# Edge passes of a graph network: a step as a pair of edge tiles with a window of 128 nodes

## The chip, the core and the metric

One core of one Trainium2 chip runs the whole network in one launch. Its engines work side by side and wait for each other by semaphores: PE (TensorE, matrix products), DVE (VectorE), ACT (ScalarE), POOL (GpSimd, which also issues indirect DMAs, the gathers of table rows), and SP, which issues the other DMAs. 16 DMA engines move the data. The metric is the device time in microseconds; lower is better. Before the change it is 3438.61 us, the median of three runs (3434.36 to 3441.44).

## The reference, cut to what matters

A graph has 3125 nodes with 256 numbers each and 50,000 edges. Each edge has a source, a destination and 384 numbers of its own. The edges are sorted by destination, and the destinations crowd at the low node numbers:

```
dst = minimum((3125 * uniform(50000) ** 2.0).astype(int32), 49999);  edges sorted by dst
e   = einsum('ehd,ehd->eh', q[src], k[dst]) * scale        # first layer: 4 heads of 64
ex  = exp(e - segment_max(e, dst)[dst]);  sa = ex / segment_sum(ex, dst)[dst]
agg = segment_sum(sa[:, :, None] * v[src], dst)
...
msg = (edge_attr @ W_edge.T + b_edge) * (x @ W_node.T + b_node)[src]   # second layer
agg = segment_sum(msg, dst)
```

Around these lie layer norms, a global attention mix with a gate, a mixture of eight dense experts, a spline layer, a hyperbolic attention and a top-1 mixture of experts, which the change leaves as they are but for addresses.

## The kernel before

The edges lie in tiles of 128 (396 tiles, with padding), the nodes in 25 tiles of 128. Three passes walk over the edges: `edge_scores` (L432), `attention_sums` (L932) and `edge_convolution` (L1579). One step of a pass handles G = 2 neighbouring edge tiles against one node tile. It makes a 0/1 matrix that says which edge belongs to which node (a one-hot) and lets PE multiply with it: in the scores to spread the node's keys over its edges, in the other two to add the edges' rows up for their nodes.

Since edges are sorted, a node tile needs a run of edge tiles. `constants` (L241) works the list of steps out on the chip: for every node tile its first and last edge tile, from these the number of steps, a running sum, and then a list with one word for each step, node tile in the high bits and first edge tile in the low nine (L358 to L368, in ten pieces of 512 words). A pair of edge tiles that two node tiles share comes twice, and each node tile's run is rounded up to whole pairs. All engines read the words of this list during the passes (`step_at`, L398: a register load, then a shift and a mask).

The scores pass takes eight steps a round. ACT copies the sources of the step (`sources`, L509), POOL gathers two rows of 128 x 512 (queries and values, L565), PE spreads the node numbers and makes the keys of each edge (L589, L597), DVE makes the one-hot, multiplies, reduces and adds into the table of scores (L680 to L701), and SP stores the values (L492). Between the steps PE also does parts of the global attention. PE waits at the start for the key table in SBUF (`k_loaded`; loaded by SP at L473, ahead of the weights and of the steps' list), and SP's loop of stores begins after some fifteen small loads.

`largest_scores` (L730) takes the maximum per node by scans on DVE. In the attention pass ACT makes the one-hot from a row of node numbers (`m.node_no`), DVE multiplies values by weights and adds PE's result into `m.sums` (L1030), 260 columns. `gated_mix` (L1075) then runs on PE, ACT and DVE; POOL has nothing in it, and its results go into the memory of `m.rows` (L1200). `node_layers` (L1214) reads `m.sums`.

In the convolution SP loads the edges' numbers, PE projects them (six products, L1689) two steps ahead, POOL gathers the nodes' rows (L1630), and DVE does the rest in this order: `message(u + 1)`, then `keep(u)`. `message` makes the one-hot (L1647), adds the bias (L1651) and multiplies (L1656); `keep` waits for PE's sum and adds it to `m.sums` (L1663):

```
def keep(r, u):
    t, i = step_at(dve, m, r * UN + u)
    dve.wait_ge(multiplied, r * UN + (u + 1 + UN))
    dve.wait_ge(kept, r * UN + (u + UN))
    at = m.sums[:, bass.ds(t, 1), 0:F]
    nc.vector.tensor_tensor(at, at, acc(u).unsqueeze(1), ALU.add).then_inc(kept, 1)
```

## Time and profile before

| what | value |
|---|---|
| median of three runs | 3438.61 us (3434.36 to 3441.44) |
| the profiled execution | 3435.62 us, its span 3433.9 us |
| mean granted clock of TensorE | 0.933 of full speed |
| busy share of the span | PE 84%, DVE 61%, POOL 34%, ACT 33% |
| moved by DMA | 477.37 MB, mean 139 GB/s |

The page gives the busy time of each engine over the whole span. A busy PE is not PE at its peak, and an average over stages says little about any one of them, so the stretches of the stages are read one by one. In a timeline line stand the start, the duration, the engine, the line of the kernel, the operation and its tiles, and in brackets how long the engine stood idle before and what ended that. An engine's name with a q (DVEq) is its sequencer, which loads words into registers and works out addresses. In a grouped line stand the busy time and the mean duration behind the bar, then the idle time just before.

### The profile page before, as it was taken

Reading aid. Unit: us, or ns where it says so; the run is one execution under the profiler, and the core shown is the slowest. Engines: PE = TensorE matmul, PEld = TensorE weight load, DVE = VectorE, ACT = ScalarE, POOL = GpSimd, SP = SyncE. Lnnn points to the kernel's source line nnn. Section 1 sums busy time; section 2 is a strip of 40 time slices with the busy share of each in tenths; the row PEclk is TensorE's granted clock in tenths of the full one; section 3 lists DMA queues with packets and bytes.
Section 4 is the critical chain, followed back from the end, with each engine's and each line's share of the span. In section 5 each row is a group of like instructions: output and inputs, shape, how many; then the busy total and the mean of one; then the engine's idle time right before and its main releaser. Section 6 shows DMA issues by size and latency. Waiting matters only on the chain. (4 is left out here: it accounts for less than half of the span.)

```text
span 3433.9 us, 59296 instructions
## 1 busy us (share of the span) xinstructions
PE 2895.3 (84%) x12458; PEld 2235.0 (65%) x12459; DVE 2102.7 (61%) x4025; ACT 1132.8 (33%) x2517; POOL 1157.0 (34%) x1264
## 2 busy tenths in 40 slices
PE   3856777757999699999987999999989995659788
PEld 2734444434555477777766888888877884546687
DVE  7457777768994635435224666666669985875511
ACT  0011212017984243333420000000018975646312
POOL 3066777751221100000005555555530005740033
PEclk9988899778999799999998999999999998989989
DMA  1398999976771100000006666666640113013344
GB/s 50 131 319 278 307 315 315 310 216 199 227 227 56 63 1 8 1 8 8 1 13 209 190 190 190 189 189 190 191 128 24 47 46 140 1 79 116 108 147 136
DMA packets 259676, 477.37 MB, mean 139 GB/s; under 512 B 31340, under 2 KB 148020, under 8 KB 258156
## 3 DMA queue, kind: packets, MB, share of 16 engines
q1 hardware_dynamic: 198510, 282.91, 25.7%
q0 software_dynamic: 61056, 193.06, 18.8%
q8 instruction: 62, 1.02, 0.1%
q14 instruction: 48, 0.39, 0.0%
HBM read 376.68 MB, written 100.16 MB: 139 GB/s over the span
## 5 line engine op out<-in xcount | busy, mean ns | idle before, releaser
L1689 PE MATMUL bank<-conv_w,conv_eT 128*128 128x256 f32 x2520 | 578.2, 379 | 0.0
L1630 POOL DMA_INDIRECT conv_h<-table_h,conv_ix x424 | 415.9, 981 | 324.1 <-ACT conv_ix L1619 240.2
L1689 PEld LDWEIGHTS bank<-conv_w,conv_eT 128*128 128x128 f32 x2520 | 479.3, 190 | 64.6
L565 POOL DMA_INDIRECT x<-table_qv,scores_ix x324 | 306.4, 946 | 263.2 <-ACT scores_ix L513 178.0
L597 PE MATMUL bank<-scores_k,scores_hotT 128*128 x864 | 283.7, 459 | 84.6 <-issue 65.7
L1422 ACT ACTIVATE area<-bank,nodes_bi,nodes_sc 128x320 f32<-128x320 f32 x320 | 197.5, 617 | 373.8 <-PE bank L1339 373.8
L1570 DVE SCALAR_TENSOR_TENSOR x<-bank,nodes_w,x 128x256 f32<-128x256 f32 x200 | 96.6, 484 | 319.6 <-PE bank L1348 319.5
L1619 ACT ACTIVATE conv_ix<-src 128x2 int32 x212 | 43.2, 204 | 709.3 <-DVE conv_msg L1656 694.1
L597 PEld LDWEIGHTS bank<-scores_k,scores_hotT 128*128 128x128 f32 x864 | 176.0, 223 | 150.9 <-issue 128.7
L1070 PE MATMUL bank<-attend_pv,rows 128*128 128x260 f32 x864 | 237.5, 404 | 25.8 <-POOL attend_pv L1004 23.8
L513 ACT ACTIVATE scores_ix<-src 128x2 int32 x216 | 43.9, 203 | 550.2 <-DVE scores_qk L687 468.6
L1070 PEld LDWEIGHTS bank<-attend_pv,rows 128*128 128x128 f32 x864 | 148.6, 191 | 114.6 <-issue 59.5
L1696 PE MATMUL bank<-conv_msg,conv_hot 128*128 128x256 f32 x848 | 217.6, 379 | 2.0 <-DVE conv_msg L1656 2.0
L1339 PE MATMUL bank<-xT,nodes_W 128*128 128x320 f32 x640 | 185.5, 444 | 0.0
L1348 PE MATMUL bank<-nodes_W,area 128*128 128x256 f32 x800 | 183.5, 384 | 0.9 <-DVE x L1570 0.9
L1339 PE MATMUL bank<-area,nodes_W 128*128 128x320 f32 x640 | 178.8, 432 | 0.0
L1696 PEld LDWEIGHTS bank<-conv_msg,conv_hot 128*128 128x128 f32 x848 | 161.3, 190 | 24.0 <-issue 2.4
L964 ACT ACTIVATE attend_far<-area,attend_minus 128x128 f32 x432 | 171.1, 397 | 16.8 <-ACT rows L970 3.1
L1663 DVE TENSOR_TENSOR sums<-sums,bank 128x256 f32 x212 | 89.3, 421 | 139.7 <-PE bank L1696 139.7
L1348 PEld LDWEIGHTS bank<-nodes_W,area 128*128 128x128 f32 x800 | 142.9, 190 | 39.2 <-issue 15.8
L1647 DVE TENSOR_TENSOR conv_hot<-area,dst 128x256 f32 x212 | 90.1, 425 | 122.6 <-issue 122.3
L1656 DVE TENSOR_TENSOR conv_msg<-conv_be,conv_h 128x512 f32<-128x512 f32 x212 | 146.7, 692 | 25.8 <-DVE conv_be L1651 22.1
(451 smaller groups left out, 5270.9 us busy)
## 6 DMA issues: line engine op xcount, KB each, us to landing
conv_eT<-in_edges SPq DMA_DIRECT2D x212, 384.0 KB, 3.3
attend_v<-edge_v SPq DMA_DIRECT2D x216, 256.0 KB, 3.0
edge_v<-x SPq DMA_DIRECT2D x162, 256.0 KB, 4.7
edge_v<-scores_qv SPq DMA_DIRECT2D x54, 256.0 KB, 4.6
hidden_rows<-top_wide SPq DMA_DIRECT2D x25, 512.0 KB, 3.2
projected<-spline_hst SPq DMA_DIRECT2D x10, 960.0 KB, 4.5
ball_hT<-projected SPq DMA_DIRECT2D x5, 1920.0 KB, 18.2
top_wd<-in_top_wd SPq DMA_DIRECT2D x8, 1024.0 KB, 13.9
```

The source lines that it names most:

```text
L565: nc.gpsimd.indirect_dma_start(out=qv(u)[:, g - u * G, :], out_offset=None, in_=m.d_qv, in_offset=bass.IndirectOffsetOnAxis(ap=ix[:, g:g + ...
L597: mm = nc.tensor.matmul(banks[u % UN][:, g * F:(g + 1) * F], hotT[:, u % UN, g * P:(g + 1) * P], k[:, bass.ds(t, 1), :].rearrange("p t f - ...
L964: nc.scalar.activation(far[:, u, g * P:(g + 1) * P], m.node_no[:, bass.ds(t * P, P)], ACT.Abs, bias=minus[:, bass.ds(i + g, 1)]).then_inc( ...
L1070: mm = nc.tensor.matmul(banks[u][:, 0:WIDE], hot[:, u, g * P:(g + 1) * P], pv[:, u, g], start=g == 0, stop=g == G - 1)
L1339: mm = nc.tensor.matmul(banks[k % HIDS][:, 0:CW], W[:, e, layer, f, o * P:(o + 1) * P], cols, start=f == 0, stop=f == FT - 1)
L1348: mm = nc.tensor.matmul(banks[HIDS + k % OUTS][:, 0:F], h2[:, f, u * P:(u + 1) * P], W[:, e, 2, f], start=f == 0, stop=f == FT - 1)
L1422: nc.scalar.activation((h1, h2)[layer][:, o, hf * CW:(hf + 1) * CW], banks[n % HIDS][:, 0:CW], ACT.Relu, scale=sc[:, layer, e, o:o + 1], b ...
L1570: nc.vector.scalar_tensor_tensor(xt, banks[HIDS + k % OUTS][:, 0:F], w[:, x * U + u, e:e + 1], xt, ALU.mult, ALU.add).then_inc(summed, 1)
L1630: nc.gpsimd.indirect_dma_start(out=h[:, u, g, :], out_offset=None, in_=m.d_h, in_offset=bass.IndirectOffsetOnAxis(ap=ix[:, u * G + g:u * G ...
L1656: nc.vector.tensor_tensor(msg[:, u], be[:, u % 2], h[:, u], ALU.mult).then_inc(ready, 1)
L1689: mm = nc.tensor.matmul(banks[u][:, g * F:(g + 1) * F], eT[:, u, g, c], w[:, c], start=c == 0, stop=c == EC - 1)
L1696: mm = nc.tensor.matmul(acc(u), hot[:, u, g], msg[:, u, g], start=g == 0, stop=g == G - 1)
```

## The change

A step becomes one of the 196 pairs of edge tiles (392 tiles, no extra ones), each with a window of 128 nodes that begins at any multiple of 64, taken from the lowest destination of the pair. If some pair reaches further than its window, all pairs are walked again with the window moved on by 128 nodes, up to 25 times; the number of such passes is worked out on the chip. The list of steps needs only the least and the greatest destination of each pair, which a new input holds pair by pair. It has four rows (step modulo 4), and a word holds the window in its low six bits, a slot in the next six and the edge tile above.

An even window is a node tile; an odd one lies across two. So the keys come twice in SBUF, as 25 tiles from node 0 and as 24 tiles from node 64 (one tile more is cleared by POOL), and the attention pass adds into two sets of accumulators, `m.acc`, which POOL clears during `largest_scores`. In `gated_mix` two DMAs shift the odd set by 64 partitions into `moved`, POOL adds it to the even set, and DVE waits for the shift before its third chunk, as the mixed results overwrite the odd set's memory. The convolution has no second set: there the one-hot and the add to `m.sums` are made in two halves of 64 nodes each, since a half belongs to one node tile.

In the scores pass PE and DVE load a step's word once and carry it in registers. Buffers change places: x, rows, keys, accumulators and the ring of gathered rows share one tensor, and later stages use its tail.

```diff
--- before.py
+++ after.py
...
-ET = -(-E // P) + G
+ET = -(-E // P)
 ET += -ET % ROW_TILES
 EP = ET * P
 NOWHERE = 1 << 20
-PACK = 9
-assert ET <= 1 << PACK and G == 2 and UN == 4
+PAIRS = ET // G
+HALF = P // 2
+WINDOWS = NP // HALF
+PASSES = -(-WINDOWS // 2)
+ROUND = PAIRS // UN
+COLUMNS = PASSES * ROUND
+LIST = COLUMNS + 7
+EDGE_AT, SLOT_AT, FIELD = 12, 6, 63
...
-FEWEST = {UN: 2, RING: FIRST + SHIFT + SECOND + 2}
-STEPS = (NT * -(-ET // G) // RING + 2) * RING
+FEWEST = {UN: ROUND, RING: -(-PAIRS // RING)}
+MOST = {UN: COLUMNS, RING: -(-COLUMNS * UN // RING)}
...
+                sp.dma_start(pairs_i[:].rearrange("r u e -> r (u e)"), a["dst_pairs"]).then_inc(paired, 16)
...
+                dve.wait_ge(paired, 16)
+                c(nc.vector.tensor_copy(pairs[:], pairs_i[:]))
+                for k, op in enumerate((ALU.min, ALU.max)):
+                    c(nc.vector.tensor_reduce(ends[:, k], pairs[:], AX.X, op))
...
+                dve.wait_ge(turned, 2)
+                c(nc.vector.tensor_copy(block_i[:], banks[0][0:UN, 0:2 * ROUND].rearrange("p (k r) -> p k r", k=2)))
+                c(nc.vector.tensor_scalar(block_i[:], block_i[:], HALF.bit_length() - 1, None, ALU.arith_shift_right))
+                c(nc.vector.tensor_tensor(span_i[:], block_i[:, 1], block_i[:, 0], ALU.subtract))
+                c(nc.vector.tensor_scalar(span_i[:], span_i[:], 1, None, ALU.arith_shift_right))
+                c(nc.vector.tensor_copy(span[:], span_i[:]))
+                c(nc.vector.tensor_reduce(most[:], span[:], AX.X, ALU.max))
...
+                c(nc.vector.tensor_scalar(edge[:], edge[:], float(1 << EDGE_AT), float(NT << SLOT_AT), ALU.mult, ALU.add))
+                c(nc.vector.tensor_tensor(passed[:], passed[:], span[:].unsqueeze(1).to_broadcast([UN, PASSES, ROUND]), ALU.add))
+                c(nc.vector.tensor_scalar(window[:], passed[:], float(WINDOWS - 1), None, ALU.min))
+                c(nc.vector.tensor_scalar(tile[:], window[:], 1, None, ALU.arith_shift_right))
+                c(nc.vector.tensor_copy(passed[:], tile[:]))
+                c(nc.vector.scalar_tensor_tensor(edge[:], passed[:], float((2 * NT + 1) << SLOT_AT), edge[:], ALU.mult, ALU.add))
+                c(nc.vector.tensor_copy(passed[:], window[:]))
+                c(nc.vector.scalar_tensor_tensor(m.steps[:, 0:COLUMNS].rearrange("p (k r) -> p k r", k=PASSES), passed[:],
+                                                 float(1 - (NT << SLOT_AT)), edge[:], ALU.mult, ALU.add))
...
+                c(nc.vector.tensor_reduce(further[:], banks[1][0:1, 0:UN], AX.X, ALU.max))
+                for j, more in enumerate((ROUND, ROUND - 1, ROUND + 1, ROUND - 1)):
+                    c(nc.vector.tensor_scalar(m.rounds[:, j:j + 1], further[:], float(ROUND), float(more), ALU.mult, ALU.add))
+                c(nc.vector.tensor_scalar(m.rounds[:, 2:4], m.rounds[:, 2:4], 1, None, ALU.arith_shift_right))
...
+def word_at(eng, m, r, k, many=RING):
+
+    return eng.value_load(m.steps[k % UN:k % UN + 1, bass.ds(r * (many // UN) + k // UN, 1)])
+
+
+def window_of(eng, v):
+
+    return eng.snap(eng.bass.s_assert_within(v & FIELD, 0, WINDOWS - 1,
+                                             skip_runtime_bounds_check_because="the steps are made of windows that exist"))
+
+
+def slot_of(eng, v):
+
+    return eng.snap(eng.bass.s_assert_within((v >> SLOT_AT) & FIELD, 0, 2 * NT - 1,
+                                             skip_runtime_bounds_check_because="the steps are made of slots that exist"))
...
-                sp.dma_start(k[:], m.d_k.rearrange("(t p) f -> p t f", p=P)).then_inc(k_loaded, 16)
+                sp.dma_start(m.k[:, NT:2 * NT], m.d_k.rearrange("(t p) f -> p t f", p=P)).then_inc(k_loaded, 16)
+                sp.dma_start(m.k[:, 0:NT - 1], m.d_k[HALF:NP - HALF, :].rearrange("(t p) f -> p t f", p=P)).then_inc(k_loaded, 16)
...
+                nc.gpsimd.memset(m.k[:, NT - 1:NT], 0.0).then_inc(k_loaded, 16)
...
+                def keys(r, u, word):
+                    v = slot_of(pe, word)
...
+                                              m.k[:, bass.ds(v, 1), :].rearrange("p t f -> p (t f)"), start=True, stop=True)
...
+                nc.gpsimd.memset(m.acc[:], 0.0)
...
-                    t, i = node_tile(act, word), edge_tile(act, word)
-                    nc.scalar.activation(far[:, u, g * P:(g + 1) * P], m.node_no[:, bass.ds(t * P, P)], ACT.Abs,
+                    b, i = window_of(act, word), edge_tile(act, word)
+                    nc.scalar.activation(far[:, u, g * P:(g + 1) * P], m.node_no[:, bass.ds(b * HALF, P)], ACT.Abs,
...
-                    t = node_tile(dve, word)
+                    slot = slot_of(dve, word)
                     dve.wait_ge(multiplied, r * RING + (u + 1 + RING))
                     dve.wait_ge(kept, r * RING + (u + RING))
-                    at = m.sums[:, bass.ds(t, 1), :]
+                    at = m.acc[:, bass.ds(slot, 1), :]
...
+        moved = st.sb("moved", [P, NT, F + HEADS])
+        shifted, cleared = st.sem("shifted"), st.sem("cleared")
...
+                sp.dma_start(moved[HALF:P], m.acc[0:HALF, 0:NT]).then_inc(shifted, 16)
+                sp.dma_start(moved[0:HALF, 1:NT], m.acc[HALF:P, 0:NT - 1]).then_inc(shifted, 16)
...
+            def _(pool):
+                nc.gpsimd.memset(moved[0:HALF, 0:1], 0.0).then_inc(cleared, 1)
+                pool.wait_ge(cleared, 1)
+                pool.wait_ge(shifted, 32)
+                for p in range(TU):
+                    at = slice(p * U, (p + 1) * U)
+                    nc.gpsimd.tensor_tensor(m.sums[:, at], m.sums[:, at], moved[:, at], ALU.add)
...
+                        if ch == 2:
+                            dve.wait_ge(shifted, 32)
...
+                def halves(word):
+                    b = window_of(dve, word)
+                    return (dve.snap(dve.bass.s_assert_within(x >> 1, 0, top, skip_runtime_bounds_check_because="the steps are made of windows that exist"))
+                            for x, top in ((b + 1, NT), (b, NT - 1)))
+
                 def message(r, u):
-                    t, i = step_at(dve, m, r * UN + u)
+                    word = word_at(dve, m, r, u, UN)
+                    i = edge_tile(dve, word)
                     s = dve.snap(r * UN + u)
                     dve.wait_ge(multiplied, s + 1)
-                    nc.vector.tensor_tensor(hot[:, u], m.node_no[:, bass.ds(t * P, P)].unsqueeze(1).to_broadcast([P, G, P]),
-                                            m.dst[:, bass.ds(i, G)].unsqueeze(2).to_broadcast([P, G, P]), ALU.is_equal)
+                    for k, t in enumerate(halves(word)):
+                        nc.vector.tensor_tensor(hot[:, u, :, k * HALF:(k + 1) * HALF],
+                                                m.node_no[:, bass.ds(t * P + k * HALF, HALF)].unsqueeze(1).to_broadcast([P, G, HALF]),
+                                                m.dst[:, bass.ds(i, G)].unsqueeze(2).to_broadcast([P, G, HALF]), ALU.is_equal)
...
-                    t, i = step_at(dve, m, r * UN + u)
+                    parts = halves(word_at(dve, m, r, u, UN))
                     dve.wait_ge(multiplied, r * UN + (u + 1 + UN))
-                    dve.wait_ge(kept, r * UN + (u + UN))
-                    at = m.sums[:, bass.ds(t, 1), 0:F]
-                    nc.vector.tensor_tensor(at, at, acc(u).unsqueeze(1), ALU.add).then_inc(kept, 1)
+                    dve.wait_ge(kept, 2 * (r * UN + (u + UN)))
+                    for k, t in enumerate(parts):
+                        rows = slice(k * HALF, (k + 1) * HALF)
+                        at = m.sums[rows, bass.ds(t, 1), 0:F]
+                        nc.vector.tensor_tensor(at, at, acc(u)[rows].unsqueeze(1), ALU.add).then_inc(kept, 1)
...
+        m.k = big[:, 0:2 * NT * F].rearrange("p (v f) -> p v f", f=F)
+        m.acc = big[:, NT * F:even + NT * (F + HEADS)].rearrange("p (v f) -> p v f", f=F + HEADS)
+        m.sums = big[:, even:even + (NT + 1) * (F + HEADS)].rearrange("p (t f) -> p t f", f=F + HEADS)
+        m.slots = big[:, even:even + IN_SUMS * G * 2 * F]
...
+    last = np.concatenate([f["dst"], np.full(EP - E, f["dst"][-1], np.int32)])
+    a["dst_pairs"] = last.reshape(ROUND, UN * G * P)
```

## Rows read from the trace of the kernel before

**Rows 1.** The page, part 1: busy us, share of span, instructions.

```profile
PE 2895.3 (84%) x12458; PEld 2235.0 (65%) x12459; DVE 2102.7 (61%) x4025; ACT 1132.8 (33%) x2517; POOL 1157.0 (34%) x1264
```

**Rows 2.** Stretches: length; busy PE, PEld, DVE, ACT, POOL; PEclk, DMA share, GB/s.

```profile
0.00:68.00 68.00, 27.24 (x130) 11.84 (x131) 44.98 (x52) 0.02 (x1) 29.42 (x20) 1.00 0.22 63
...
169.70:765.30 595.60, 406.97 (x1414) 251.09 (x1414) 430.50 (x881) 91.48 (x318) 419.30 (x439) 0.86 0.92 294
...
790.30:1052.30 262.00, 237.51 (x864) 148.59 (x864) 231.76 (x435) 226.70 (x650) 57.53 (x216) 0.98 0.72 216
1052.30:1109.40 57.10, 55.65 (x257) 34.71 (x257) 15.37 (x33) 24.32 (x43) 0.00 (x0) 1.00 0.05 14
...
1808.00:2561.00 753.00, 734.93 (x3394) 646.64 (x3394) 453.98 (x850) 42.56 (x209) 415.90 (x424) 0.99 0.65 189
```

**Rows 3.** Timeline of the setup: start us, us, instruction; last line DMA landing.

```profile
1.98 4.26 POOL L294 IOTA const_number<- 25x4960 f32 x1
...
3.38 11.89 DVE L317 CAST dst<-const_dst_i 128x396 f32<-128x396 int32 x1 [3.25 <-DMA const_dst_i<-in_dst_tiles]
...
9.54 5.50 POOL L301 MEMSET sums<- 128x6500 f32 x1
...
20.07 10.35 POOL L311 TENSOR_TENSOR pick<-ident 128x64 bf16<-128x64 f32 x1
...
67.36 0.33 DVE L367 TENSOR_SCALAR area<-xT 1x352 int32<-1x352 f32 x1
...
x<-in_x SPq DMA_DIRECT2D x1, 3200.0 KB, 13.8
```

**Rows 4.** Scores: gathers and score adds (durations ns, first and last start), and one stretch.

```profile
L565 POOL DMA_INDIRECT x<-table_qv,scores_ix x324: 940/946/1157, 171.5 to 729.0; - x162
...
L701 DVE TENSOR_TENSOR scores<-scores,scores_dot x216: 168/169/1026, 198.0 to 755.4; 128x8 f32 x108
...
450.00:550.00 100.00, 73.52 (x294) 48.77 (x292) 76.46 (x158) 20.33 (x70) 75.64 (x80) 0.93 0.97 314
```

**Rows 5.** Timeline of the opening of the scores pass.

```profile
170.19 7.28 SPq L474 DMA_DIRECT2D vec<-in_mix_wk  x1
...
188.64 9.77 SPq L492 DMA_DIRECT2D edge_v<-x  x6
...
197.81 0.94 POOL L565 DMA_INDIRECT x<-table_qv,scores_ix  x1 [6.46 <-ACT scores_ix L513]
```

**Rows 6.** The adds of the attention pass: durations, first and last start.

```profile
L1030 DVE TENSOR_TENSOR sums<-sums,bank x216: 418/425/427, 800.5 to 1051.1; 128x260 f32 x108
```

**Rows 7.** Timeline of the largest scores, the mix, and the stage after.

```profile
766.66 0.17 DVE L806 COPY largest_tails<-largest_reach 99x4 f32<-99x4 f32 x1
...
1066.19 0.95 DVE L1200 TENSOR_TENSOR rows<-bank,mix_gate 128x320 f32<-128x320 f32 x2 [3.09 <-ACT mix_gate L1174]
...
1109.56 14.69 POOL L1307 TENSOR_TENSOR x<-x,vec 128x1280 f32<-128x1280 f32 x5 [67.82 <-POOLq L1091]
...
1115.68 3.00 DVE L1465 TENSOR_TENSOR vec<-vec 128x256 f32<-128x256 f32 x1
```

**Rows 8.** The convolution and three comparisons: source rows, grouped lines, timeline.

```profile
L1656 DVE TENSOR_TENSOR conv_msg<-conv_be,conv_h x212: 691/692/694, 1828.6 to 2557.6; 128x512 f32<-128x512 f32 x106
...
L400 DVEq TENSOR_LOAD <-area x856: 298/306/1179, 173.4 to 2558.3; - x172
...
L1647 DVE TENSOR_TENSOR conv_hot<-area,dst 128x256 f32 x212 | 90.1, 425 | 122.6 <-issue 122.3 <-PE bank L1696 0.4
L1663 DVE TENSOR_TENSOR sums<-sums,bank 128x256 f32 x212 | 89.3, 421 | 139.7 <-PE bank L1696 139.7
L1504 DVE TENSOR_TENSOR area<-sums,nodes_inv 128x256 f32<-128x256 f32 x25 | 8.8, 419 | 0.2
...
L727 DVE TENSOR_SCALAR context<-bank,scores_total 32x32 f32<-32x32 f32 x8 | 2.0, 248 | 0.1
...
1053.61 0.22 DVE L1180 TENSOR_TENSOR mix_b<-bank,bg 128x64 f32<-128x64 f32 x1 [2.08 <-PE bank L1104]
```

More of the change, by code:

```diff
@@ new lines, in constants @@
+        pairs = st.sb("pairs", [ROUND, UN, G * P])
+        ends = st.sb("ends", [ROUND, 2, UN])
+        block_i = st.sb("block_i", [UN, 2, ROUND], I32)
+        span = st.sb("span", [UN, ROUND])
+        span_i = st.sb("span_i", [UN, ROUND], I32)
+        most = st.sb("most", [UN, 1])
+        further = st.sb("further", [1, 1])
+        passed = st.sb("passed", [UN, PASSES, ROUND])
+        edge = st.sb("edge", [UN, PASSES, ROUND])
+        window = st.sb("window", [UN, PASSES, ROUND], I32)
+        tile = st.sb("tile", [UN, PASSES, ROUND], I32)
@@ L326, in _ @@
-                dve.sem_inc(tables, 1)
-                dve.wait_ge(turned, 3)
-                for k in range(2):
-                    c(nc.vector.tensor_reduce(peak[:, k:k + 1], banks[1 + k][0:ALL, 0:R], AX.X, ALU.max))
-                dve.sem_inc(tables, 1)
-                dve.wait_ge(turned, 5)
-                end, first, count, ones, ends, begin, shift, step = (work[:, k] for k in range(8))
-                c(nc.vector.tensor_reduce(work[:, 0:2], banks[3][0:1, 0:2 * ALL].rearrange("p (k c t) -> p k t c", k=2, c=ROW_TILES),
-                                          AX.X, ALU.max))
@@ L351, in _ @@
-                c(nc.vector.tensor_tensor(begin, ends, count, ALU.subtract))
-                c(nc.vector.scalar_tensor_tensor(shift, begin, -float(G), first, ALU.mult, ALU.add))
-                c(nc.vector.scalar_tensor_tensor(shift, tile_no[0:1], float(1 << PACK), shift, ALU.mult, ALU.add))
-                c(nc.vector.tensor_copy(step, shift))
-                c(nc.vector.tensor_tensor(step[:, 1:NT], shift[:, 1:NT], shift[:, 0:NT - 1], ALU.subtract))
-                dve.sem_inc(tables, 1)
@@ L370, in _ @@
+                c(nc.vector.tensor_scalar(m.rounds[:, 2:4], m.rounds[:, 2:4], 1, None, ALU.arith_shift_right))
             @block.tensor
             def _(pe):
+                pe.wait_ge(made, 1)
                 pe.wait_ge(tables, 1)
-                for c in range(ROW_TILES):
-                    for t in range(NT):
-                        mm = nc.tensor.matmul(banks[0][0:R, c * NT + t:c * NT + t + 1], same[:, t, c * R:(c + 1) * R], one[:],
-                                              start=True, stop=True)
@@ L398, in step_at @@
[L398 to L414 removed]
+                for k in range(2):
+                    nc.tensor.transpose(banks[0][0:UN, k * ROUND:(k + 1) * ROUND], ends[:, k], m.ident[0:ROUND, 0:ROUND]).then_inc(turned, 1)
@@ new lines, in rounds @@
+                def rounds(begin, end):
+                    with dve.Fori(begin, end) as r:
+                        for x, word in zip(carried, round_of(r, [dve.snap(x) for x in carried], True)):
+                            dve.reg_mov(x, word)
+                last = last_round(dve, m, RING)
+                carried = [dve.alloc_register(f"scores_word{j}") for j in range(3)]
+                for u in range(3):
+                    word = word_at(dve, m, 0, u)
+                    dve.reg_mov(carried[u], word)
+                    if u < 2:
+                        one_hot(0, u, word)
```

414 lines of the change are left out of this document (177 added, 237 removed).

## The prediction

> **What bounds the kernel now.** The page gives the size first: a span of 3433.9 us in which PE is busy for 84% [rows 1]. The table of stretches then shows that this average hides stages with different limits, and the change reaches six of them [rows 2]. In the setup (0 to 68 us) no engine is full: the lists of steps are worked out in one chain, and that chain ends the stage at 67.7 us. In the scores pass (169.7 to 765.3) POOL and the DMA engines are the fullest. In the attention pass PE, DVE and ACT are all near 87 to 91%. In the gated mix PE is at 97%, and so it is in the edge convolution (98%). So a step is worth something else in each pass, and I read its price from that pass alone. The profiled execution took 3435.6 us; the three timed runs have the median 3438.6 (3434.4 to 3441.4), so the profiled one lies inside their spread and I make the sum on 3435.6.
>
> **How many steps go.** The counts are in the rows: 212 steps in the convolution [rows 8], 216 in scores and attention [rows 4, 6]. After the change there are 392/2 = 196 pairs, so 49 rounds of four in the convolution, and 25 rounds of eight (200 steps, four of them filler) in the other two. Each pass loses 16 steps. This holds if one pass over the pairs is enough, that is if no pair's highest block of 64 nodes lies two or more above its lowest. The destinations are the sorted 3125 u^2, so 256 neighbouring edges span at most about 3125 x 2 x 256/50000 = 32 nodes, half a block; one pass it is.
>
> **Setup: minus 48.5 us.** Removed is the whole chain of table, counts, scans and ten 512-wide pieces that ends at 67.36 + 0.33 us [rows 3]. What is left ends when the last of three things does. The input x lands at about 17.5 us (issued at 3.6 behind one more load, 13.8 us to land). POOL converts the lines once they have landed, at about 7 us, then counts nodes. Its work here is 29.4 us now [rows 2]; less 10.35 of one operation that stood beside DVE's 12 us one, 5.50 of a fill that moves [rows 3] and some 4 of a list that goes, 9 are left, so it ends near 16. DVE does one copy and two reductions of 1024 numbers and some 25 operations of 0.2 us (L806 [rows 7] is such a small one), about 10 us. DVE stands still where POOL holds it up: its copy of dst took 11.89 us beside a chain of POOL fills [rows 3]. So I put the end at 19 us; between 18 and 23 is possible. 67.7 - 19.2 = 48.5.
>
> **Scores: minus 27 us.** In the steady stretch POOL issues 80 gathers in 100 us, that is 2.50 us for a step, while the DMA engines are 97% busy; DVE, 76%, has room [rows 4]. DVE's and PE's saved reads of the list therefore bring nothing in this stretch. 16 x 2.50 = 40 us go. Against it stands the opening. PE can't begin before the keys are in, and POOL, whose ring of eight steps is full after 16 gathers of 1.25 us, goes on only at 197.8 [rows 5]. The change loads the keys twice, 3.1 MB more in front of everything else on SP's queue, which at the 294 to 314 GB/s of this stage [rows 2, 4] is over 10 us. SP is also held: the transfer behind the first key load waited 7.28 us for its issue, and some 11 us of small issues lie between it and the first store at 188.6 [rows 5]; behind two key loads that first store comes at 200 to 206, and POOL's second round needs it. I take 13 us, from a least of 8 to a most of 20. 40 - 13 = 27.
>
> **The largest scores: plus 3 us.** The clearing of the new accumulators moves into this stage: 13,000 numbers a partition, twice the 6500 that took 5.50 us [rows 3], so 11 us of POOL from the stage's start at 765.4. The scans need no POOL. But DVE's copy at 766.66 could be held like the one of 11.89 us until the memset ends at 776.4, which is 10 us [rows 3, 7]; if not, it costs nothing. I take 3, nearer to nothing, because this copy repeats one column and isn't a straight copy of a table. The Trainium skill, SBUF — State Buffer, "SBUF: two separate sides", says that POOL shares a pair of ports with VectorE and that a VectorE operation is locked out only if it has two SBUF inputs against a POOL operation that reads SBUF, or runs in a two-port mode. By that rule the scans pass beside a memset, and the 11.89 us copy agrees with the second case; the sum would be 0 or 10.
>
> **Attention: minus 18.7 us.** 216 accumulations start between 800.5 and 1051.1, so 250.6/215 = 1.166 us a step [rows 6]; 16 of them are 18.7. The window takes the place of the node tile in the same number of instructions, and DVE's add goes to another table with the same 260 columns.
>
> **Mix: plus 2.5 us.** Two transfers shift the odd accumulators by 64 partitions (3.3 MB, the size of x, which took 13.8 us [rows 3]), so they land at about 1064 to 1067. DVE's first write that must wait for them is at 1066.19 [rows 7]. No row shows a transfer inside SBUF; at half the speed it would land at 1080, 14 us late. Then POOL adds five chunks of 1300, like the five of 1280 that took 14.69 us [rows 7]; they end before 1090, inside the stage. Beside such POOL work a DVE operation on two SBUF tiles took 3.00 us [rows 7], and one or two of the mix's meet it. Bounds 0 and 17; the row of x is nearest, so I take 2.5.
>
> **Convolution: minus 38.5 us.** Products start from 1828.6 to 2557.6: 729.0/211 = 3.455 us a step, PE full. DVE waited for PE 139.7 us in front of the adds, 0.66 us a step, so its own round is 2.80 us now [rows 8]. The change adds to that round:
> - the second half of the add. It has 64 partitions and the same 256 columns, so the same 0.42 us [rows 8];
> - a one-hot made in two halves of 2 x 64 columns. A row of 64 columns takes 0.22, one of 256 takes 0.425 [rows 8]; the two follow each other at about 0.25, so 0.22 more than now;
> - register work. A read of the list takes 0.31 us and the gap before the one-hot is 0.58 (122.3/211) [rows 8]. No read is added, only an "and", an add and a shift for each half: 0.1 us.
> Sum 2.80 + 0.42 + 0.22 + 0.10 = 3.54 us, just over PE's 3.455: DVE becomes the bound. 196 x 3.54 = 694 against 212 x 3.455 = 732.5. Bounds: if DVE stays hidden, 196 x 3.455 = 677, a gain of 55; if none of the address work folds and is hidden, 3.85, 755, a loss of 22. Queued behind DVE's second add is the next message, and PE waits for that only after more than a step.
> The reason for the full 0.42 stands in rows: eight small operations at changing partitions took 2.0 us, 8 x 248 ns, end to start, while 25 at the same partitions overlapped (8.8 us for 25 x 419 ns) [rows 8]. The Trainium skill, VectorE: DVE Perf Modes, "Two Vector instructions with no wait between them", says that an instruction whose input or output starts in another group of 32 partitions than the last one's starts only when the earlier ones have finished. Without that rule the second half would follow after 0.35 and the step would be 3.47.
>
> **At no cost.** POOL clears one key tile before its first gather (a few tenths, while PE waits 20 us for keys). The list comes back as four rows instead of one. The later stages change addresses only.
>
> **Sum.** -48.5 - 27 + 3 - 18.7 + 2.5 - 38.5 = -127.2, and 3435.6 - 127.2 = 3308.
>
> **Rivals.**
> 1. PE stays the bound of the convolution. For it: DVE's 0.66 us of waiting is nearly what is added, and register work runs beside DVE's operations. Against: the sum above. The convolution gains 55 instead of 38.5: 3292.
> 2. DVE goes well over, to 3.8 us a step (its address work in full behind each operation). For it: the 0.58 us gaps are such work. The convolution loses 12: 3435.6 - 127.2 + 38.5 + 12 = 3359.
> 3. Slower than before, by DVE alone: the convolution's step costs over 4.19 us. The other terms give 88.7 us, so (732.5 + 88.7)/196 = 4.19 is the point from which this decides. It needs 1.39 us on top of today's 2.80: both reads of the list exposed (0.62), the 0.58 gap doubled and 0.64 of halves give 4.64 at worst. At 4.3 the time is 3435.6 - 88.7 + 110 = 3457. Against: one of the two reads lies inside the wait for PE now.
> 4. The list does not get shorter: some pair needs a second pass, and all 196 steps are walked again in each of three passes, 196 x (2.50 + 1.17 + 3.54) = 1413 us more. The 32 nodes above exclude it.
> 5. The openings eat the scores' gain: keys and stores 20 us late, memset 10, shift 14. 3308 + 7 + 7 + 12 = 3334.
>
> **How the numbers follow.** Forecast as it stands 45%, rival 1 22%, rival 2 13%, rival 5 15%, rival 3 4%, rival 4 under 1%. The range that holds 8 of 10 reaches from rival 1 with a shorter opening and nothing lost in mix and largest scores (3292 - 16 = 3276) to a little past rival 2, 3365. A measurement of this kernel tells 0.2% (7 us) from no change; all cases but 3 and 4 are faster by more, so faster 0.95, same 0.01, slower 0.04.
>
> **What would show it.** Counts of 196 and 200 in the rows of the three passes; the first batch statistics at about 20 us; gathers still 1.25 us apart, POOL's second round of gathers near 211 less the 48 of the setup; the attention add every 1.17 us; in the convolution a step of 3.5 us, DVE's wait for PE in front of the adds shrunk to almost nothing, and PE waiting for messages. The forecast is wrong if PE still ends every step there (too slow), or if the step is 3.7 or more, or if the scores pass costs more than 2.55 us a step.

## The result and the profile after

The kernel after takes 3326.83 us (median of ten runs, 3321.91 to 3346.40), the kernel before on the same chips 3440.03 (ten runs); the ratio is 0.9679, with a 95% interval of 0.9652 to 0.9706. The profiled execution took 3321.79 us, 113.8 less than the one before. The forecast was 3308, the range 3276 to 3365.

The page's busy line of the kernel after (answers [rows 1]):

```profile
PE 2761.1 (83%) x11931; PEld 2138.9 (64%) x11932; DVE 2115.0 (64%) x4233; ACT 1115.8 (34%) x2437; POOL 1076.1 (32%) x1189
```

The stretches of the kernel after: setup, scores, largest scores, attention, mix, convolution (answers [rows 2], same columns):

```profile
0.00:28.00 28.00, 0.48 (x3) 0.20 (x4) 21.28 (x28) 0.02 (x1) 12.19 (x17) 1.00 0.58 160
127.70:687.00 559.30, 364.66 (x1334) 226.50 (x1334) 395.75 (x817) 88.31 (x302) 389.52 (x408) 0.87 0.91 296
687.00:721.60 34.60, 8.42 (x39) 6.29 (x39) 29.29 (x30) 4.42 (x10) 11.09 (x2) 0.50 0.39 126
721.60:982.80 261.20, 223.78 (x800) 137.25 (x801) 213.06 (x403) 216.53 (x602) 43.02 (x201) 0.98 0.68 201
982.80:1048.90 66.10, 59.45 (x257) 36.78 (x257) 16.56 (x33) 24.32 (x43) 15.01 (x6) 0.92 0.28 62
1749.00:2448.00 699.00, 680.95 (x3137) 598.49 (x3137) 532.75 (x1177) 39.07 (x193) 370.78 (x392) 0.98 0.64 188
```

Stage by stage (first instruction of a stage to the first of the next), the profiled gain lies elsewhere than forecast:

| stage | forecast | measured | before and after, us |
|---|---|---|---|
| setup | -48.5 | -40.0 | 67.4, 27.4 |
| scores | -27 | -36.2 | 595.6, 559.4 |
| largest scores | +3 | +9.6 | 25.0, 34.6 |
| attention | -18.7 | -1.0 | 262.1, 261.1 |
| mix | +2.5 | +9.1 | 57.1, 66.2 |
| convolution | -38.5 | -53.3 | 755.4, 702.1 |
| all others | 0 | -2.0 | |
| sum | -127.2 | -113.8 | |

The timeline of the kernel after, in the setup, the opening of the scores, the largest scores and the mix (answers [rows 3, 5, 7]):

```profile
11.61 2.36 POOL L301 TENSOR_TENSOR big<-xT,big 64x1152 bf16<-64x1152 f32 x1
11.61 2.39 DVE L327 TENSOR_SCALAR const_span_i<-const_span_i 4x49 int32<-4x49 int32 x1
...
15.07 2.88 POOL L310 IOTA area<- 128x3264 f32 x1
15.22 3.38 DVE L334 TENSOR_SCALAR const_edge<-const_edge 4x1225 f32<-4x1225 f32 x1
...
24.84 1.42 DVE L341 SCALAR_TENSOR_TENSOR area<-const_passed,const_edge 4x1225 int32<-4x1225 f32 x1
...
136.48 16.99 SPq L435 DMA_DIRECT2D vec<-in_mix_wk  x1
...
162.21 0.39 PE L551 MATMUL bank<-big 128*128 x1 [38.56 <-issue]
...
687.03 10.93 POOL L765 MEMSET big<- 128x13000 f32 x1 [8.99 <-POOLq L428]
688.34 9.65 DVE L787 COPY largest_tails<-largest_reach 98x4 f32<-98x4 f32 x1
...
1001.58 0.89 DVE L1200 TENSOR_TENSOR big<-bank,mix_gate 128x320 f32<-128x320 f32 x2 [8.12 <-DMA mix_moved<-big]
1001.70 14.74 POOL L1094 TENSOR_TENSOR big<-big,mix_moved 128x1300 f32<-128x1300 f32 x5 [18.62 <-DMA mix_moved<-big]
```

To be seen: two small DVE operations of the setup end with the POOL operation beside them (L327 with L301; L334 0.65 us after L310), and each step of the list costs up to 1.42 us for 1225 columns. SP's third load waits 17 us for its issue and PE gets its keys 34.5 us into the scores. A copy of 98 x 4 numbers ends with POOL's memset, at 698.0 us. The first mixed product comes 18.8 us into the mix (13.8 before) because the shift lands then.

Rows of single lines of the kernel after: the attention pass's register work and adds, and the convolution's products (durations in ns, first and last start; answers [rows 6, 8]):

```profile
L1015 DVEq ALU_OP  x400: 45/45/50, 732.1 to 981.3; - x134
L1015 DVEq FUSED_REGOPS  x200: 69/69/75, 732.2 to 981.3; - x100
L1015 DVE TENSOR_TENSOR big<-big,bank x200: 416/425/428, 732.3 to 981.5; 128x260 f32 x100
...
L1664 DVE TENSOR_TENSOR conv_msg<-conv_be,conv_h x196: 691/691/711, 1768.7 to 2443.5; 128x512 f32<-128x512 f32 x196
```

The kernel before had one register operation at that add, and no single ones on its line:

```profile
L1030 DVEq FUSED_REGOPS  x216: 92/106/121, 800.3 to 1051.0; - x108
```

An attention step takes (981.5 - 732.3)/199 = 1.252 us; before, 1.166 [rows 6]. A convolution step takes (2443.5 - 1768.7)/195 = 3.461 us; before, 3.455 [rows 8]: PE still ends it.

DVE's grouped lines in the convolution after, with the idle time in front of each and what ended it:

```profile
L1673 DVE TENSOR_TENSOR big<-big,bank 64x256 f32 x391 | 163.7, 419 | 55.6 <-PE bank L1706 27.5 <-issue 9.3
L1654 DVE TENSOR_TENSOR conv_hot<-area,dst 128x128 f32 x390 | 96.5, 288 | 65.0 <-issue 64.5 <-PE bank L1706 0.6
```

The wait for PE in front of the adds shrank from 139.7 us [rows 8] to 27.5, but not to almost nothing, as the forecast has it; and the open time in front of the one-hot halved (122.3 to 64.5).

### The profile page after: what moved, and what is told of

It reads as the page before. It is cut to its first block and busy times, and to the rows that moved or that the text cites. A ratio compares the mean times of both kernels' runs of the same rounds, so it can differ in the third digit from the quotient of the medians.

```text
span 3320.0 us, 55617 instructions
## 1 busy us (share of the span) xinstructions
PE 2761.1 (83%) x11931; PEld 2138.9 (64%) x11932; DVE 2115.0 (64%) x4233; ACT 1115.8 (34%) x2437; POOL 1076.1 (32%) x1189
## 3 DMA queue, kind: packets, MB, share of 16 engines
q0 software_dynamic: 56960, 180.47, 17.1%
## 5 line engine op out<-in xcount | busy, mean ns | idle before, releaser
L1699 PE MATMUL bank<-conv_w,conv_eT 128*128 128x256 f32 x2328 | 534.2, 379 | 0.0
L1630 POOL DMA_INDIRECT conv_h<-table_h,conv_ix x392 | 370.9, 946 | 313.7 <-ACT conv_ix L1619 249.9
L527 POOL DMA_INDIRECT big<-table_qv,scores_ix x300 | 283.9, 946 | 119.9 <-issue 81.5
L1570 DVE SCALAR_TENSOR_TENSOR big<-bank,nodes_w,big 128x256 f32<-128x256 f32 x200 | 96.5, 484 | 321.2 <-PE bank L1348 321.1
L559 PE MATMUL bank<-big,scores_hotT 128*128 x800 | 246.5, 436 | 28.8 <-issue 12.3
L1055 PE MATMUL bank<-attend_pv,attend_hot 128*128 128x260 f32 x800 | 223.8, 403 | 38.9 <-POOL attend_pv L988 25.0
L1055 PEld LDWEIGHTS bank<-attend_pv,attend_hot 128*128 128x128 f32 x800 | 137.2, 191 | 125.3 <-issue 78.2
L559 PEld LDWEIGHTS bank<-big,scores_hotT 128*128 128x128 f32 x800 | 155.7, 212 | 80.2 <-issue 61.0
L1673 DVE TENSOR_TENSOR big<-big,bank 64x256 f32 x392 | 164.1, 419 | 55.7 <-PE bank L1706 27.5
L551 PE MATMUL bank<-big 128*128 x200 | 59.6, 298 | 150.5 <-DVE scores_hotT L652 103.2
L1348 PEld LDWEIGHTS bank<-nodes_W,area 128*128 128x128 f32 x800 | 142.9, 190 | 40.2 <-issue 16.8
L948 ACT ACTIVATE attend_far<-area,scores 128x128 f32 x400 | 156.3, 395 | 17.8 <-ACT attend_hot L954 0.2
## 6 DMA issues: line engine op xcount, KB each, us to landing
ball_hT<-projected SPq DMA_DIRECT2D x5, 1920.0 KB, 18.7
```

Source lines behind the costliest of these rows:

```text
L527: nc.gpsimd.indirect_dma_start(out=qv(u)[:, g - u * G, :], out_offset=None, in_=m.d_qv, in_offset=bass.IndirectOffsetOnAxis(ap=ix[:, g:g + ...
L559: mm = nc.tensor.matmul(banks[u % UN][:, g * F:(g + 1) * F], hotT[:, u % UN, g * P:(g + 1) * P], m.k[:, bass.ds(v, 1), :].rearrange("p t f ...
L948: nc.scalar.activation(far[:, u, g * P:(g + 1) * P], m.node_no[:, bass.ds(b * HALF, P)], ACT.Abs, bias=minus[:, bass.ds(i + g, 1)]).then_i ...
L1055: mm = nc.tensor.matmul(banks[u][:, 0:WIDE], hot[:, u, g * P:(g + 1) * P], pv[:, u, g], start=g == 0, stop=g == G - 1)
L1348: mm = nc.tensor.matmul(banks[HIDS + k % OUTS][:, 0:F], h2[:, f, u * P:(u + 1) * P], W[:, e, 2, f], start=f == 0, stop=f == FT - 1)
L1570: nc.vector.scalar_tensor_tensor(xt, banks[HIDS + k % OUTS][:, 0:F], w[:, x * U + u, e:e + 1], xt, ALU.mult, ALU.add).then_inc(summed, 1)
```

## The experiments

Stage lengths in us, each from one profile:

| kernel | setup | tables | scores | largest | attention | mix | convolution | span |
|---|---|---|---|---|---|---|---|---|
| before | 67.4 | 78.7 | 595.6 | 25.0 | 262.1 | 57.1 | 755.4 | 3433.9 |
| after | 27.4 | 77.0 | 559.4 | 34.6 | 261.1 | 66.2 | 702.1 | 3320.0 |
| e1 | 27.3 | 77.2 | 557.5 | 34.2 | 252.3 | 72.7 | 704.5 | 3318.4 |
| e2 | 25.6 | 78.1 | 560.9 | 34.6 | 261.8 | 69.6 | 661.0 | 3282.6 |
| e3 | 67.4 | 78.0 | 594.3 | 25.0 | 262.4 | 57.1 | 598.5 | 3275.6 |
| e4 | 27.6 | 77.4 | 562.8 | 24.7 | 260.9 | 71.7 | 702.0 | 3320.2 |
| e5 | 25.6 | 83.0 | 539.1 | 34.2 | 261.7 | 87.3 | 702.1 | 3327.7 |
| e6 | 26.7 | 78.1 | 561.5 | 34.6 | 261.8 | 79.3 | 701.7 | 3335.4 |
| e8 | 25.4 | 76.9 | 569.2 | 34.6 | 266.5 | 69.6 | 701.2 | 3333.1 |
| e9 | 25.8 | 78.5 | 563.8 | 34.6 | 260.8 | 57.1 | 701.6 | 3313.8 |
| e10 | 26.1 | 77.6 | 562.0 | 34.6 | 261.9 | 66.2 | 701.8 | 3323.1 |
| e11 | 25.3 | 77.6 | 534.6 | 24.3 | 252.3 | 72.7 | 703.8 | 3288.8 |
| e12 | 25.0 | 76.7 | 537.6 | 24.3 | 252.6 | 71.7 | 704.4 | 3286.3 |
| e13 | 25.2 | 77.2 | 534.2 | 24.3 | 252.4 | 69.1 | 704.2 | 3284.6 |

The scores stage lasts 559.4 to 563.8 us, and the setup 25.4 to 27.6, in kernels with the same code for it (after, e2, e4, e6, e9 and e10; for the setup e8 too); a single difference of that size tells nothing.

**e1_layout: the attention pass.**

```diff
-EDGE_AT, SLOT_AT, FIELD = 12, 6, 63
+WINDOW_AT, SLOT_AT, EDGES, FIELD = 9, 15, 511, 63
...
-    ... s_assert_within((v >> SLOT_AT) & FIELD, 0, 2 * NT - 1, ...
+    ... s_assert_within(v >> SLOT_AT, 0, 2 * NT - 1, ...
```

> The kernel after, with the fields of a step's word in another order: edge tile in the low nine bits, window in the next six, slot on top. So DVE's slot in the attention pass needs one shift instead of a shift and a mask, while ACT's window needs a shift and a mask instead of a mask alone; in the setup the list is made without the multiplication of the edge tiles and with one operation more of the 1225-wide kind. Theory A: an attention step (1.256 us in the kernel after, 1.166 before) ends by DVE's register work between the read of the list and the add, two single operations of some 0.075 us each more than before. Then the step falls to about 1.17 us, the stage from 261.2 to about 244, the whole from 3321.8 to about 3303. Theory B: ACT's window addresses set the step. Then it stays at 1.256 or rises to 1.3 and more. Theory C: the other table of accumulators costs the time. Then 1.256 as before. The convolution stays at 3.453 us a step if DVE has slack there.

Measured: 252.3 us for the stage, (970.5 - 729.9)/199 = 1.209 us a step (the 1.256 of the expectation is 1.252 by the rows above). The single register operations are gone from the add:

```profile
L1016 DVEq FUSED_REGOPS  x200: 103/118/143, 729.7 to 970.3; - x100
L1016 DVE TENSOR_TENSOR big<-big,bank x200: 420/426/429, 729.9 to 970.5; 128x260 f32 x100
```

Inside a round the steps stand 1.09 us apart (1.165 in the kernel after, 1.075 before), so theory A is right for these: DVE's register work ended them, although DVE is busy for only 82% of the stage in the kernel after. ACT's longer address did not show there. But the step in which the loop turns takes 1.95 us in e1, 1.79 after, 1.70 before: 25 turns, each 0.25 us longer than before, are 6 of the 8 us by which the stage misses the expected 244. DVE's next register operation starts 0.27 us after the start of the branch in e1 and 0.19 in the kernels before and after; in e8, whose attention code is that of the kernel after word for word, 0.29. There the turn takes 1.91 us and the step ahead of it 1.30 instead of 1.16, and the stage is 5 us longer. So the same loop costs more or less although its code is the same; why was not tried. The whole did not get shorter: the mix took 6.5 us more, which leads to e6.

**e2_conv_cut_after and e3_conv_cut_before: DVE's own round in the convolution.**

```diff
-for c in range(EC):
+for c in range(1):
```

> The kernel after, with only the first third of the edges' numbers projected in the convolution (two products a step left out of each three; the output is not the network's). PE's step falls to about 1.8 us, so what is left is DVE's own round. Theory of the recorded sum: 3.54 us a step. Rival: the second half of the add and of the one-hot lies over the reads of the list, which stood open before; then about 3.1 us, the shortest steps that the kernel after already shows (3.09). With the same cut in the kernel before, 2.80 by the recorded sum.

> The kernel before, with the same two thirds of the projection left out of the convolution. DVE's own round by the recorded sum: 2.80 us a step. The difference to the kernel after with the same cut is the price of the halves: 0.74 us by the recorded sum, about 0.3 if most of it lies over the reads of the list.

Measured, the products of e2 and then of e3:

```profile
L1664 DVE TENSOR_TENSOR conv_msg<-conv_be,conv_h x196: 691/691/735, 1769.1 to 2405.8; 128x512 f32<-128x512 f32 x196
```

```profile
L1656 DVE TENSOR_TENSOR conv_msg<-conv_be,conv_h x212: 691/693/710, 1822.9 to 2398.3; 128x512 f32<-128x512 f32 x106
```

In both, PE waits for DVE's message in front of the sums of every step (157.6 us of 400 in e2, 108.3 in e3), so DVE's round sets the step. (2405.8 - 1769.1)/195 = 3.265 us with the halves, (2398.3 - 1822.9)/211 = 2.727 without. The halves cost 0.54 us, between the 0.74 of the sum and the 0.3 of the rival, and DVE's round stays 0.19 us under PE's 3.455: that is why PE remained the bound.

**e4_tails: the hold in the largest scores.**

```diff
-nc.vector.tensor_copy(tails[:, 0], W[:, :, edge]).then_inc(scans, 1)
+nc.scalar.activation(tails[:, 0], W[:, :, 0 if j else ROW - 1], ACT.Copy).then_inc(scans, 1)
...  (and the copies of the reaches likewise)
```

> The kernel after, with the four copies of tail columns in the largest scores (SBUF to SBUF) moved from DVE to ACT; POOL clears the accumulators at the same place. Theory A: only a straight copy is held while POOL fills memory, scans are not. Then the stage falls from 34.6 us to about 25.5, the whole by 9. Theory B: any operation of DVE is held while POOL fills. Then the first scan after the fill's start ends at its end, 11 us into the stage, and the stage stays at 34 to 35.

Measured: 24.7 us, theory A. The timeline of e4, POOL's fill and DVE's operations beside it:

```profile
691.10 10.93 POOL L765 MEMSET big<- 128x13000 f32 x1 [8.99 <-POOLq L428]
...
691.14 1.23 DVE L801 TENSOR_TENSOR_SCAN largest_reach<-area 98x512 f32<-98x512 f32 x1 [14.40 <-PEq L428]
692.35 0.22 DVE L804 MEMSET largest_carried<- 4x198 f32 x1
692.60 4.55 DVE L811 TENSOR_TENSOR_SCAN largest_W<-area,bank 98x512 f32<-98x512 f32 x4
```

Scans run at their usual length beside the same fill that held the copy for 9.65 us. The Trainium skill, SBUF — State Buffer, "SBUF: two separate sides", says that the ports POOL shares with VectorE are an exclusive lock, taken by a VectorE operation in a two-port mode, or by one with two SBUF inputs if the POOL operation reads SBUF. The fill only writes. Copy held, scans not: the traces agree, though the mode of the copy stands in none of them.

**e5_keys: the opening of the scores.**

```diff
+if tt:                                   # in the node tables, after a group of five tiles
+    sp.dma_start(k[:, NT + lo:NT + hi], tables[1][lo * P:hi * P, :]...)
+    sp.dma_start(k[:, first:hi - 1], tables[1][first * P + HALF:(hi - 1) * P + HALF, :]...)
...  (the scores pass then loads only the last group of both sets)
```

> The kernel after, with four fifths of both sets of keys loaded already during the node tables (two loads for each group of five tiles, once the group's rows are stored); the scores pass loads only the last group of each. Theory A: the opening of the scores pass is set by the bytes in front of the first product, two sets of keys (6.4 MB) beside 16 gathers. Then the first add comes some 22 to 25 us into the stage instead of 43.1, the stage falls from 559.4 to about 540, and the node tables, where the DMA engines have room, grow by no more than 3. Theory B: SP's small issues and the first stores set it. Then the gain is at most 7 us.

Measured: 539.1 us, theory A. The first add starts at 148.9, 16.8 us into a stage that begins at 132.1:

```profile
L683 DVE TENSOR_TENSOR scores<-scores,scores_dot x200: 168/169/1008, 148.9 to 655.0; 128x8 f32 x100
```

The pause of POOL after its first 16 gathers, beyond their pace of 1.25 us, is gone. It was 6.15 us before and 20.2 in the kernel after:

```profile
170.25 0.94 POOL L527 DMA_INDIRECT big<-table_qv,scores_ix  x1 [20.51 <-ACT scores_ix L474]
```

The tables grew by 6 us, as their end awaits the last loads; e11 drops that wait and its tables take 77.6.

**e8_reload: the carried words of the scores, undone.**

```diff
-def keys(r, u, word):
-    v = slot_of(pe, word)
+def keys(r, u):
+    v = slot_of(pe, word_at(pe, m, r, u))
...  (likewise at the other three uses)
```

> The kernel after, with one part undone: in the scores pass PE and DVE read a step's word from the list at each use again, as in the kernel before, instead of once and carried in registers. Theory A: the small pauses between the gathers of the steady stretch (18 over 0.05 us in the kernel before, beside the turns of the passes; none in the kernel after) come from these reads. Then they return and the stage grows from 559 by 6 to 12 us. Theory B, that of the prediction: the gathers' own pace of 1.25 us hides the reads, and the stage stays within 2 us of 559.

Measured: 569.2 us, 9.8 more than in the kernel after and 5.4 more than in the longest profile with the same scores code (e9): theory A, and against the prediction. One of the two groups of gathers, those into the ring's last two places, in the kernel after and then in e8:

```profile
L527 POOL DMA_INDIRECT scores_qv<-table_qv,scores_ix x100: 942/946/949, 145.1 to 655.8; - x100
```

```profile
L527 POOL DMA_INDIRECT scores_qv<-table_qv,scores_ix x100: 942/946/948, 142.8 to 663.3; - x100
```

The same 100 gathers last as long each, but take 520.5 us from first to last instead of 510.7. From the starts of all gathers: the time lost beyond 1.25 us a gather, without the pause of the opening, is 17.7 us in the kernel before, 7.0 after, 17.1 in e8; in the five other kernels with the scores code of the kernel after it is 8.3 to 11.3. So the reads cost 6 to 10 us; whether PE's or DVE's was not separated. In all of these kernels the stage ends some 31 us after its last gather (655.8 and 687.0 in the kernel after), so what the gathers lose is what the stage loses.

**e6_mix, e9_noshift, e10_fill: the mix.**

```diff
 e6
-sp.dma_start(moved[HALF:P], m.acc[0:HALF, 0:NT]).then_inc(shifted, 16)
+for p in range(TU):
+    sp.dma_start(moved[HALF:P, lo:lo + U], m.acc[0:HALF, lo:lo + U]).then_inc(shifted[p], 16)
...
-if ch == 2:
-    dve.wait_ge(shifted, 32)
+dve.wait_ge(shifted[ch - 2], 32)
 e9
-both transfers, DVE's wait and POOL's block
 e10, in each attention step ahead of the wait for the weighted values
+pe.wait_ge(kept, s + 1)                 # moved up
+nc.tensor.matmul(banks[u][:, 0:64], m.ident[:], m.ident[:, 0:64], start=True, stop=True)
```

> The kernel after, with the shift of the odd accumulators in five pieces of five tiles, and DVE's and POOL's wait in front of each chunk only for its own pieces. Theory A: the mix is longer than before by DVE's wait for the whole shift and by what follows from it. Then DVE's first mixed product is written about 14 us into the stage as before (18.8 in the kernel after), and the stage falls from 66.1 to 57 to 59. Theory B: the stage is longer because the granted clock falls to half at its start, as in e1 and e4 (72.7 and 71.7 us); then it stays at 66 to 73 although no product waits for the shift.

> The kernel after, with the two transfers that shift the odd accumulators, DVE's wait for them and POOL's five adds left out of the mix (so the sums of the first layer lack the odd windows). In e1, e4, e5, e6 and e8 TensorE's granted clock fell to 0.5 as the mix began, in the kernel before it stayed at 1.0 there. Theory A: the shift and POOL's adds bring the fall; then the clock stays at 1.0 and the stage is 57 us as in the kernel before. Theory B: what lies ahead of the mix brings it (in the attention pass PE is busy for 0.857 of the stage, 0.907 in the kernel before); then the clock falls all the same and the stage is 63 us or more.

> The kernel after, with one small product more on PE in each step of the attention pass (the identity with 64 of its own columns, some 0.12 us, written where the step's sum is written next), put where PE waits for DVE's weighted values. It changes no result. Theory A (the shift brings the fall of the clock in the mix): the clock falls as in the other variants, the mix takes 66 to 80 us. Theory B (PE's pauses in the pass ahead bring it): the clock stays at 1.0 as the mix begins, DVE's first mixed product is written at 18 to 19 us (it waits for the shift), and the stage takes 62 to 66 us; the attention pass itself stays at 261 us, since DVE ends its steps.

Measured: 79.3, 57.1 and 66.2 us. The mix of e9 and of e10 (length, busy PE, PEld, DVE, ACT, POOL, clock, DMA share, GB/s):

```profile
987.30:1044.40 57.10, 55.65 (x257) 34.70 (x257) 15.37 (x33) 24.33 (x43) 0.00 (x0) 1.00 0.04 14
```

```profile
985.70:1051.90 66.20, 59.56 (x257) 36.91 (x257) 16.45 (x33) 24.32 (x43) 15.04 (x6) 0.92 0.28 62
```

And of e6, two single microseconds at the start of the mix, then the whole of it (same columns):

```profile
986.40:987.40 1.00, 0.93 (x8) 0.96 (x9) 0.00 (x0) 0.00 (x0) 0.31 (x1) 1.00 0.00 0
987.40:988.40 1.00, 0.94 (x6) 0.65 (x5) 0.58 (x3) 0.40 (x2) 0.00 (x0) 0.60 0.82 177
...
986.40:1065.70 79.30, 78.09 (x257) 48.89 (x257) 17.85 (x33) 24.56 (x44) 15.22 (x6) 0.70 0.22 51
```

In e6 no product waits for the shift, yet the same 257 matrix instructions take 78.1 us of PE, against 55.65 at the clock of 1.0 in e9: the granted clock fell from 2.4 to 1.2 GHz in the second microsecond of the mix. It fell so, at the start, in e1, e2, e4, e5, e6, e8, e11 and e12 (mix 69.6 to 87.3 us); it did not in the kernel before, e3 and e9 (57.1), nor in the kernel after, e10 and e13, where it fell only later, after PE had stood still for the shift or for DVE. After, e2, e4, e8 and e10 differ in nothing that the mix executes. So the mix of this kernel has two outcomes, and the profiled one is the milder. Theory A of e9 fits its one profile, as does chance; e11 speaks against it, below. The extra product of e10 is no remedy: e12 has it and fell.

**e11_all, e12_all_fill, e13_border: all together.**

```diff
 e11: e1, e4, e5 and e6, with
+pe.wait_ge(m.keys_loaded, 32 * (TU - 1))
-def distance(word, u, g):
-    b, i = window_of(act, word), edge_tile(act, word)
+def distance(at, u, g):
+    b, i = at
 e12: e11 with the product of e10
 e13: e11 with, at the end of the attention pass,
+pe.wait_ge(kept, many * RING + 2)
+for u in range(2):
+    nc.tensor.matmul(banks[u][:, 0:F], m.ident[:], m.node_no[:, 0:F], start=True, stop=True)
```

> The kernel after with the edits of e1, e4, e5 and e6 together, and three small ones: the node numbers and zeros that POOL writes in the setup are written during the node tables, ACT takes a step's window and edge tile out of its word once instead of twice in the attention pass, and the loads of the keys are awaited only by the first product of the scores pass. By the stages of those runs: setup 23 us (no POOL work beside the list), scores 539, largest scores 25, attention 250, the rest as in the kernel after, which is 3262 and the mix: 57 if the clock stays, 66 to 87 if it falls as the mix begins. So 3320 to 3350 if the gains are given back in the mix and 3265 to 3290 if they are kept. The rival says given back: e1, e4, e5 and e6 each gained 9 to 20 us in their stage and the whole was no shorter.

> The same with the small product of e10 in each step of the attention pass, on PE alone. If PE's pauses in that pass bring the fall of the clock in the mix, the clock stays at 1.0 as the mix begins, the mix takes 57 to 60 us, and the whole is 5 to 20 us shorter than without the product. If they do not, both kernels take the same time within 3 us.

> The kernel of e11 with two products more on PE at the very end of the attention pass (the identity with 256 node numbers, some 0.45 us each, into banks that are free by then), while DVE still adds the last sums. PE stands still for 1.5 to 1.9 us between its last product of the attention pass and its first of the mix, in the kernel before too; with them for about 1 us. In e11 the clock falls with the first product of the mix, ahead of the first byte of the shift, so the transfers don't bring that fall. Theory A: the pause at the border brings it. Then the clock stays at 1.0 as the mix begins, the mix takes 57 to 62 us instead of 72.7, and the median is 5 to 15 us below the 3283.9 of e11. Theory B: the pause does not decide it. Then the mix stays at 66 to 73 us, or varies from run to run as it did among the other variants, and the median is within 4 us of e11's.

Measured: e11 3283.89 us (five runs, 3273.04 to 3290.67), ratio to before 0.9552 (0.9526 to 0.9578); e12 3281.39, 0.9547 (0.9523 to 0.9572); e13 3286.33 (six runs), 0.9558 (0.9522 to 0.9594). All three are below the kernel after (0.9679) and the same among each other. The gains are kept, except for 6 us in the mix. Three single microseconds around the start of the mix in e11, same columns:

```profile
936.60:937.60 1.00, 0.00 (x0) 0.00 (x0) 0.16 (x1) 0.00 (x0) 0.00 (x0) 1.00 0.00 0
937.60:938.60 1.00, 0.91 (x5) 0.94 (x6) 0.00 (x0) 0.00 (x0) 0.31 (x1) 0.64 0.00 0
938.60:939.60 1.00, 1.00 (x7) 1.00 (x7) 0.00 (x1) 0.00 (x1) 0.00 (x0) 0.50 0.82 177
```

The clock is down before the DMA engines have moved a byte of the shift, so the shift does not bring this fall. In e13 the clock held at the border; what held PE up some 6 us later is in its timeline:

```profile
942.00 6.07 POOL L1127 TENSOR_TENSOR big<-big,mix_moved 128x1300 f32<-128x1300 f32 x2 [4.90 <-DMA mix_moved<-big]
942.03 3.24 DVE L1224 TENSOR_TENSOR mix_hid<-mix_hid,mix_b 128x320 f32<-128x320 f32 x1
```

An add of 0.49 us with two SBUF inputs takes 3.24 beside POOL's add, the length of one of those; PE then waits for it, and the clock falls. In pieces the shift lets POOL start earlier, and there its adds meet DVE's. With one profile of each it stays open whether the shorter pause at the border kept the clock up in e13; the medians show no gain from it.

## Why the prediction was right or wrong

**Setup, -48.5, measured -40.0.** The chain that went was named rightly; the term that failed is the time of what is left, 19 us put and 27.7 measured. Its "some 25 operations of 0.2 us" overlook that the list is made for 25 passes at once: eight operations on 1225 columns, 0.79 to 1.42 us each. And the holds by POOL, foreseen for the copy of dst, fell on other operations: L327 and L334 lost 2.2 and 2.7 us, and the two in front of L327, beside POOL's casts, about 1 us each.

**Scores, -27, measured -36.2.** The opening is right: POOL's pause grew by 14.0 us, 13 were taken, and e5 shows that the loads of the keys set it. The step that failed is "DVE's and PE's saved reads of the list therefore bring nothing in this stretch", as the sum then gave them nothing in the whole stage: the 2.50 us a step of one stretch left out 17.7 us of pauses elsewhere. Of these, 10.6 went in the kernel after (6 to 9 in the profiles with the same scores code), and in e8 they are back.

**Largest scores, +3, measured +9.6.** The upper bound of 10 was the answer. The value was drawn towards zero by the thought that this copy isn't a straight one; e4 shows that it is held all the same.

**Attention, -18.7, measured -1.0.** The step that failed is "the same number of instructions": true for the engine, not for its sequencer. The slot needs a shift and a mask as two register operations of their own, where the node tile's shift was part of the address. 0.09 us a step for 200 steps are 18 us, the whole gain. DVE is busy for 88% of this stage before [rows 2]; the rest of each step is no slack, since its reads and addresses stand there, and the sum gave them no price.

**Mix, +2.5, measured +9.1.** The shift landed at 18.8 us into the stage, 5.0 us late where 2.5 were taken, inside the bounds of 0 and 17. The step that failed is to take the delay for the whole price. What was not in the sum is what the stall set off: PE stood still and went on at half the clock, 59.45 us of PE for the 55.65 before. In eight profiles of the other variants the clock fell at the start of the mix and cost more than the stall. What decides it is open.

**Convolution, -38.5, measured -53.3.** The step that failed is "DVE becomes the bound": PE still ends every step, which the prediction itself named as a sign that it is wrong, and rival 1 (22%) holds. The sum for DVE was 3.54 us; e2 measures 3.265, of which 0.54 are the halves (0.74 taken). The rest of the error is the base, 2.73 instead of 2.80. The full price of the second add is in the trace: its start follows the first one's by 0.44 us. What the sum left out is that a read of the list runs beside the two halves (in one step it starts 0.12 us ahead of the second and ends within it): the open time in front of the one-hot fell from 0.58 to 0.33 us.

**The whole.** 3308 against a profiled 3321.8 comes from errors of both signs (scores and convolution 24 us too careful, the other four 39 us too hopeful, 2 us elsewhere); the single terms were worse than the total, and that it came this close is luck.

## What to carry to other kernels

In a loop of about a microsecond, count an engine's register reads, shifts and masks as instructions with a price of their own, and lay out packed words so that the field on the critical engine needs one shift; an engine that is busy for 82%, as DVE here, may have no slack at all. Price a saving on a queue by the pauses over the whole stage, not by one steady stretch. POOL work that is "off the path" can hold a VectorE operation for nearly its full length (a copy of 0.17 us for 9.65 beside a fill, an add of 0.49 for 3.24 beside an add), so put it beside operations that pass, as the scans did beside the fill.

## What the runs showed of the hardware beyond that

- The step in which the same loop turns took 1.79 us in the kernel after and 1.91 in e8, and the one ahead of it 1.16 and 1.30, with the code of the loop unchanged: 261.1 and 266.5 us for the stage.
- After the granted clock fell to 0.5 at the start of the mix, it stayed there for some 27 us (e2, e8) to 65 us (e5) although PE was busy nearly all that time (86.2 of 87.3 us in e5).
- A transfer inside SBUF: the shift of 3.2 MB landed 18 us after its issue, where the same bytes of x took 13.8 from HBM [rows 3].
